# Two of the five rounds that split the last layer's input are made by GpSimd instead of ScalarE and VectorE

## Chip, cores, metric

One Trainium2 chip, all 8 cores. The batch of 128 graphs is shared out, 16 graphs to a core; each core runs the same program on its own graphs and the cores don't talk to each other. The metric is the device time in microseconds of the slowest core, for one execution of the whole program.

## What is computed

Four graph layers follow each other, each with a residual and a LayerNorm, on x of 128 graphs x 128 nodes x 256 features and an adjacency matrix of 128 x 128 for each graph. The change lies in what feeds layer 3:

```python
x = layernorm(x + L0_attention(x, ...))     # 8 heads, softmax plus adjacency terms
x = layernorm(x + L1_sage(x, adj, W))
x = layernorm(x + L2_diffusion(x, adj, ...))
# layer 3
Wh = x @ W
e = leaky_relu(Wh @ a1 + (Wh @ a2).T, 0.2)
attention = softmax(where(adj > 0.5, e, NEG_INF), axis=1)
x = layernorm(x + elu(attention @ Wh))
```

## The kernel before

`program` writes one queue of instructions for each engine. Each layer has a method for each engine that does one stage of one graph, and the slots of the layers are interleaved by a loop: in slot s, layer 3 works on g = s - 32, layer 2 on g = s - 16, layer 1 on g = s. With 16 graphs to a core (`G`), layer 2's tail lies beside layer 3's head. The order on each engine is thus written out ahead; semaphores hold the engines to each other. Where a slot has parts of two layers, layer 3's come first.

**Feed.** The matrix products of layers 1 to 3 take x as a sum of two float16 halves, turned so that features lie on partitions. `Feed` makes this in rounds of two graphs: `round` is ScalarE's copy of x (two graphs, 128x512) to float16, the high half (L996); `rest` is VectorE's subtraction x - high, the low half (L1003); `turn` is SyncE's transposing transfer of both halves (L1017) into one of four blocks. The halves have two buffers, picked by the parity of the round, and a buffer is free again when its transfer has landed (`fed`). TensorE's `project` waits on `fed`. Rounds 0 to 7 are layer 1's, 8 to 15 layer 2's, 16 to 23 layer 3's. `AHEAD` is 3, so the last five, 19 to 23, are made in layer 3's slots g = 0, 2, 4, 6 and 8: on ScalarE at the head of the slot, before `slope` (leaky relu, L1581), on VectorE near the end of the slot, between `statistics` (L907) and `variance` (L911). Round k is first read by TensorE in the slot four later than the one in which it is made.

**Layer 3 on the engines.** For graph g, VectorE scales the score columns (`column`, L1632), takes max(h, 0) + x (`above_zero`, L1638), the row maxima (`largest`, L1647), the scaled product (`share`, L1653) and LayerNorm's statistics. ScalarE makes the leaky relu, the exponential part of elu (`below_zero`, L1587 and L1591), the softmax exponentials (L1597) and LayerNorm's result for some graphs (L932). GpSimd has, in `Layer3.gpsimd`: the roots of the variances for two graphs at a time (`Norm.root`, L918, L920, L926), LayerNorm's result for every even graph below 12 (L1557), and the sum of elu's two parts (`add_halves`, L1575), which the statistics of that graph wait for. In slot g, GpSimd has the root of graphs g-5 and g-4 if g is odd, then the even graph's result, then `add_halves(g-2)`, and then layer 2's part of the slot.

In layer 3's slot 3, layer 2's part is the root of its own last two graphs, 14 and 15, whose results ScalarE makes in slots 4 and 5. The last VectorE sum of layer 2 (L1383, graph 15) lies in slot 2, behind round 20's subtraction; `add_halves(0)` waits for it.

Of the kernel before, what the change touches and what calls it, by code (L numbers as in the profile page):

```python
# [19 lines left out]
ALU = mybir.AluOpType  # L20
# [26 lines left out]
def wait(eng, sem, count):  # L47

    if count > 0:
        eng.wait_ge(sem, count)  # L50


class Chain:


    def __init__(self, eng, sem):
        self.eng, self.sem, self.n = eng, sem, 0
# [74 lines left out]
class Spread:  # L132
# [10 lines left out]
    def turn(self, pe, run, columns):  # L143

        wait(pe, self.read, run)
        for i in range(columns.shape[1]):
            last = self.nc.tensor.transpose(self.bank[:, BANK // 2 + 128 * i:BANK // 2 + 128 * (i + 1)],
                                            columns[:, i:i + 1].to_broadcast([128, 128]), self.ident[:])
        last.then_inc(self.turned, 1)
# [80 lines left out]
class Layer0:  # L230
# [167 lines left out]
    def gpsimd(self, pool, g):  # L398
        m, r = divmod(g, 2)
        if r == 0 and m + 1 < PAIRS_OF_GRAPHS:  # L400
            self.make_gate(pool, m + 1)
        if r == 1 and m + 1 < PAIRS_OF_GRAPHS:
            self.add_bias(pool, m + 1)
        if g >= 1:
            self.root(pool, g - 1)
# [477 lines left out]
def there(g):  # L883
    return 0 <= g < G
# [58 lines left out]
class Feed:  # L943
# [8 lines left out]
    BESIDE = {0: 5, 2: 6, 4: 7, 10: 8, 12: 9, 14: 10}  # L952
    LAST = 3 * PAIRS_OF_GRAPHS

    def __init__(self, nc, mem, sh, bank, layer0, norm):
        self.nc, self.sh, self.layer0, self.norm = nc, sh, layer0, norm
        layer0.feed = self

        self.halves = [mem.sb(f"halves{p}", [N, 2, 2, D], F16) for p in range(2)]
        self.turned = [half[:, part].rearrange("p k (c n) -> p (k c) n", n=N) for half in (layer0.w_hi, layer0.w_lo) for part in (Q, K)]  # L960

        self.turned_first = [layer0.xt[:, k].rearrange("p k n -> p (k n)").bitcast(F16).rearrange("p (c n) -> p c n", n=N) for k in range(self.FIRST)]
        self.hi_done, self.lo_done = map(mem.sem, "x_hi x_lo".split())
        self.fed = [mem.sem(f"x_fed{p}") for p in range(2)]

        self.projected = []
# [14 lines left out]
        return self.turned_first[k] if k < self.FIRST else self.turned[k % self.BUFFERS]  # L981

    def copy_hi(self, act, k):
        if k > 0:
            self.round(act, k + self.AHEAD - 1)

    def copy_lo(self, dve, k):
        if k > 0:
            self.rest(dve, k + self.AHEAD - 1)

    def round(self, act, k):
        if k >= self.LAST:
            return
        nodes = self.nodes(act, k)
        wait(act, self.fed[k % 2], 16 * (k // 2))
        self.nc.scalar.copy(self.halves[k % 2][:, :, 0, :], nodes).then_inc(self.hi_done, 1)  # L996

    def rest(self, dve, k):
        if k >= self.LAST:
            return  # L1000
        nodes = self.nodes(dve, k)
        dve.wait_ge(self.hi_done, k + 1)
        self.nc.vector.tensor_tensor(self.halves[k % 2][:, :, 1, :], nodes, self.halves[k % 2][:, :, 0, :], ALU.subtract).then_inc(self.lo_done, 1)  # L1003

    def turn(self, sp, k):
        sp.wait_ge(self.lo_done, k + 1)
        if k < self.FIRST:
            if k < WHOLE:
                sp.wait_ge(self.layer0.proj_done, 1 + PIECE_ORDER.index((k, V1)))
            else:  # L1010
                sp.wait_ge(self.layer0.xt_lo_done, k - WHOLE + 1)
        elif k < self.FIRST + self.BUFFERS:
            sp.wait_ge(self.layer0.proj_done, 1 + PIECE_ORDER.index((PAIRS_OF_GRAPHS - 1, KB)))
        else:
            layer, pair = divmod(k - self.BUFFERS, PAIRS_OF_GRAPHS)
            sp.wait_ge(self.projected[layer], 2 * pair + 2)
        sp.dma_start_transpose(self.block(k), self.halves[k % 2][:].rearrange("p i h d -> p (i h d)")).then_inc(self.fed[k % 2], 16)  # L1017
# [427 lines left out]
class Layer3:  # L1445
# [100 lines left out]
    def gpsimd(self, pool, g):  # L1546
        nc, n, norm = self.nc, self.FIRST + g, self.norm
        if there(g - 4):
            old = g - 4
            if old >= G - 2:  # L1550
                norm.root(pool, n - 4, 1, shifted=old < G - 1)
            elif old % 2 == 1:
                norm.root(pool, n - 4, 2)
                if old < self.ENDING:
                    i = (n - 5) % Norm.DEPTH
                    pool.drain()
                    nc.gpsimd.tensor_scalar(self.sh.x[:, old - 1, :], norm.y[i][:], norm.rstd[:, i:i + 1], norm.shift[:, i:i + 1], ALU.mult,  # L1557
                                            ALU.add).then_inc(self.even_done, 1)
        if there(g - 2) and g - 2 < G - 2:
            self.add_halves(pool, nc.gpsimd, g - 2)  # L1560

    def add_halves(self, eng, ops, g):

        n, norm = self.FIRST + g, self.norm
        eng.wait_ge(self.eh_done, g + 1)
        if g < Norm.DEPTH:
            norm.free(eng, n)
        elif g % 2 == 0:
            eng.wait_ge(self.even_done, (g - Norm.DEPTH) // 2 + 1)
        else:  # L1570
            eng.wait_ge(norm.ln_done, self.FIRST + (g - Norm.DEPTH) // 2 + 1)
        if g == 0:
            eng.wait_ge(norm.y_done, n)
        eng.wait_ge(self.pos_done, g + 1)
        ops.tensor_tensor(norm.y[n % Norm.DEPTH][:], self.e_h[g % 2], self.pos[g % 2], ALU.add).then_inc(norm.y_done, 1)  # L1575
# [334 lines left out]
```

## Time and profile before

| | us |
|---|---|
| median of three timed executions | 286.14 |
| lowest | 286.13 |
| the profiled execution | 285.96 |
| span of its slowest core (core 6), first to last instruction | 284.2 |
| spans of all cores | 282.9 to 284.2 |

The span is what the profile's clock shows; some 1.8 us of the device time lie around it. One of the three executions took 310.43 us and is a disturbed one; the other two are within 0.01 us. Times of the trace are in microseconds from the start of core 6's span. Layer 3 begins at about 238 us.

### The profile page before, as it was taken

The numbers are of one execution on the slowest core, as the hardware profiler recorded it, in microseconds if no ns is written. First come the engines' busy times: TensorE is split into PE (matmuls) and PEld (weight loads), VectorE is DVE, ScalarE is ACT, GpSimd is POOL, SyncE is SP. The second block draws the span as 40 slices with busy tenths as digits, with TensorE's granted clock in tenths as the row PEclk, the third lists the DMA queues.
The fourth block names the chain that finished last, engine by engine and source line by source line (L and its number), as shares of the span: only waits on it lengthen the run. The fifth ranks groups of instructions, "written<-read, shape, count | busy, mean of one in ns | idle before, by whom it ended". The sixth has DMA issues, their size and how long they took to land.

```text
span 284.1 us, 6167 instructions; the slowest of 8 cores (282.9 to 284.2 us)
## 1 busy us (share of the span) xinstructions
PE 262.6 (92%) x1852; PEld 190.8 (67%) x1852; DVE 227.2 (80%) x685; ACT 215.4 (76%) x653; POOL 145.9 (51%) x281
## 2 busy tenths in 40 slices
PE   6989999999999999999999999999999999767860
PEld 5858778777777778777866665555676667545640
DVE  0366988798878997887798669996789999989883
ACT  1278869778789788887898645799778886887864
POOL 1131630732805848045088576547566556276874
PEclk9999999999999999999999999999999999999996
DMA  5899999100000000000034415034411222313313
GB/s 156 243 154 303 185 209 326 77 0 2 1 3 0 2 1 2 0 2 1 3 74 28 86 37 77 0 76 91 58 37 38 40 41 49 63 38 61 126 64 123
DMA packets 32257, 20.46 MB, mean 72 GB/s; under 512 B 26336, under 2 KB 28768, under 8 KB 31840
## 3 DMA queue, kind: packets, MB, share of 16 engines
q1 hardware_dynamic: 32224, 20.06, 31.4%
q8 instruction: 15, 0.25, 0.4%
q14 instruction: 18, 0.15, 0.2%
HBM read 11.67 MB, written 2.10 MB: 48 GB/s over the span
## 4 chain that ended last, share of the span: by engine, by line
issue 33%; POOLq 21%; POOL 17%; PE 13%; DMA 6%; DVE 4%; SPq 3%; ACT 2%; ACTq 0%; DVEq 0%
PE bank L88 8%; DMA s_x<-in_x 6%; POOLq L372 4%; POOLq L924 4%; POOLq L370 3%; POOLq L358 3%; POOL n_shift L926 3%; POOL a_xb L339 2%; PE bank L1429 2%; POOL n_y L1575 2%; POOL a_w_raw L1543 2%; PE bank L1439 2%; POOLq L354 2%; POOLq L374 2%; POOL s_x L375 2%
## 5 line engine op out<-in xcount | busy, mean ns | idle before, releaser
L446 ACT ACTIVATE bank<-bank,a_negmax 128x128 f32<-128x128 f32 x128 | 43.9, 349 | 7.5 <-DVE a_negmax L577 7.5
L589 DVE SCALAR_TENSOR_TENSOR a_prob<-bank,a_weight,a_gate 128x128 f32<-128x128 f32 x128 | 36.0, 344 | 1.1
L353 POOL TENSOR_TENSOR a_gate<-a_exp_adj,s_adj 128x256 f32<-128x256 f32 x8 | 5.8, 728 | 59.8 <-ACT a_exp_adj L439 59.8
L819 PE MATMUL bank<-a_w_out,a_ctx_t 128*128 128x256 f32 x128 | 30.8, 383 | 0.0
L446 ACT ACTIVATION_READ_ACCUMULATOR bank<-bank,a_negmax 128x1 f32 x128 | 27.7, 217 | 0.0
L88 PE MATMUL bank<-a_xt_hi,a_w_hi 128*128 128x256 f16 x96 | 26.3, 274 | 0.0
L88 PE MATMUL bank<-a_xt_hi,a_w_lo 128*128 128x256 f16 x96 | 26.2, 273 | 0.0
L88 PE MATMUL bank<-a_xt_lo,a_w_hi 128*128 128x256 f16 x96 | 26.2, 273 | 0.0
L577 DVE TENSOR_REDUCE a_negmax<-bank 128x4 f32<-128x512 f32 x32 | 20.6, 685 | 6.7 <-PE bank L781 6.4
L819 PEld LDWEIGHTS bank<-a_w_out,a_ctx_t 128*128 128x128 f32 x128 | 23.5, 193 | 3.1
L932 ACT ACTIVATE s_x<-n_y,n_shift,n_rstd 128x256 f32<-128x256 f32 x41 | 23.9, 591 | 1.1 <-POOL n_shift L926 1.1
L907 DVE BATCH_NORM_STATS2 n_stats<-n_y 128x6 f32<-128x256 f32 x48 | 20.1, 419 | 1.1 <-POOL n_y L1575 0.7
L1003 DVE TENSOR_TENSOR f_halves<-s_x,f_halves 128x512 f16<-128x512 f32 x24 | 17.5, 734 | 4.0 <-ACT f_halves L996 3.7
L792 PE MATMUL bank<-s_ident,a_prob 128*128 128x128 f32 x128 | 19.4, 274 | 1.1 <-DVE a_prob L589 1.0
L792 PEld LDWEIGHTS bank<-s_ident,a_prob 128*128 128x128 f32 x128 | 15.4, 141 | 6.9 <-issue 2.9
L920 POOL TENSOR_TENSOR n_rstd<-n_veps,s_minus_half 128x2 f32<-128x2 f32 (+1 forms) x25 | 17.7, 708 | 3.7
L454 ACT COPY a_prob_t<-bank 128x512 f32<-128x512 f32 x32 | 18.7, 588 | 0.9 <-PE bank L792 0.9
L1732 PE MATMUL bank<-a_xt,d_e_att 128*128 128x256 f32 x32 | 11.1, 430 | 8.1 <-DVE a_xt L1653 8.1
L1117 ACT ACTIVATE b_xw<-bank,b_w_scale 128x512 f32<-128x512 f32 x16 | 11.0, 688 | 9.9 <-PE bank L88 6.3
L763 PE MATMUL bank<-a_xt,a_w_raw 128*128 128x256 f32 x64 | 17.7, 432 | 0.0
L805 PE MATMUL bank<-a_prob_t,a_v 128*64 128x128 f32 x256 | 17.5, 279 | 0.0
L781 PEld LDWEIGHTS bank<-a_k_t,a_q_t 64*128 64x128 f32 x256 | 17.0, 189 | 0.4
(209 smaller groups left out, 789.1 us busy)
## 6 DMA issues: line engine op xcount, KB each, us to landing
a_xt<-in_xt SPq DMA_DIRECT2D x8, 256.0 KB, 12.5
s_x<-in_x SPq DMA_DIRECT2D x2, 1024.0 KB, 15.8
result<-s_x SPq DMA_DIRECT2D x7, 256.0 KB, 2.1
a_w_raw<-in_w_qkv SPq DMA_DIRECT2D x4, 256.0 KB, 5.0
s_adj_t<-in_adj_t SPq DMA_DIRECT2D x1, 1024.0 KB, 17.0
s_adj<-in_adj SPq DMA_DIRECT2D x1, 768.0 KB, 17.6
a_w_raw<-in_w_qkv SPq DMA_DIRECT2D x1, 512.0 KB, 7.2
a_w_out<-in_w_out SPq DMA_DIRECT2D x1, 512.0 KB, 12.3
```

What stands on the lines that cost most here:

```text
L88: last = nc.tensor.matmul(dst, left[a][kt], right[b][kt], start=i == 0, stop=i == len(passes) - 1)
L446: last = nc.scalar.activation(block, block, ACT.Exp, bias=self.negmax[s][:, c:c + 1], accum_out=self.rowsum[s][:, c:c + 1])
L454: self.nc.scalar.copy(self.prob_t[s][:].rearrange("p c n -> p (c n)"), self.ps_prob_t[s][:]).then_inc(self.turned_sb, 1)
L577: self.nc.vector.tensor_reduce(self.negmax[s][:], self.ps_score[s][:].rearrange("p (c n) -> p c n", c=HEAD_PAIRS), op=ALU.max, axis=AX.X, ...
L589: last = nc.vector.scalar_tensor_tensor(out=self.prob[s][:, c, :], in0=self.ps_score[s][:, c * N:(c + 1) * N], scalar=self.weight[s][:, c: ...
L763: last = nc.tensor.matmul(dst[:, i * 2 * N:(i + 1) * 2 * N], self.w_raw[:, part, kt, columns], x[:, kt, :], start=kt == 0, stop=kt == KT - 1)
L792: last = nc.tensor.transpose(self.ps_prob_t[s][:, c * N:(c + 1) * N], self.prob[s][:, c, :], self.sh.ident[:])
L805: last = nc.tensor.matmul(self.ps_ctx[64 * s:64 * s + 64, c * N:(c + 1) * N], self.v[m % 2][:, gg, first:first + DH], self.prob_t[s][:, c, ...
L819: last = nc.tensor.matmul(self.ps_out[:, 0:D], self.ctx_t[:, c, :], self.w_out[:, c, :], start=c == 0, stop=c == HEAD_PAIRS - 1)
L907: return chain.mark(self.nc.vector.bn_stats(self.stats[n % self.DEPTH][:], self.y[n % self.DEPTH][:]))
L920: root = nc.gpsimd.tensor_tensor(self.rstd[:, columns], self.veps[:, columns], self.sh.minus_half[:, 0:count], ALU.pow)
L932: self.nc.scalar.activation(self.sh.x[:, n % G, :], self.y[i][:], ACT.Identity, bias=self.shift[:, i:i + 1], scale=self.rstd[:, i:i + 1]). ...
```

## The change

Rounds 20 and 22 (slots 2 and 6 of layer 3) are taken from ScalarE and VectorE. In their place GpSimd does the copy, a drain and the subtraction, at the end of its own slot 2 and slot 6, behind `add_halves(0)` and `add_halves(4)`. The low half has a semaphore of its own when it is made there, on which SyncE's transfer waits; the counts of the other rounds leave out the two. Buffers, transfers and what TensorE reads are the same. Both rounds use the same one of the two buffers.

```diff
+    BY_POOL = (20, 22)
...
     def copy_hi(self, act, k):
-        if k > 0:
+        if k > 0 and k + self.AHEAD - 1 not in self.BY_POOL:
             self.round(act, k + self.AHEAD - 1)

     def copy_lo(self, dve, k):
-        if k > 0:
+        if k > 0 and k + self.AHEAD - 1 not in self.BY_POOL:
             self.rest(dve, k + self.AHEAD - 1)
+
+    def others(self, k):
+
+        return k - sum(other < k for other in self.BY_POOL)
+
+    def both(self, pool, k):
+        nodes, half = self.nodes(pool, k), self.halves[k % 2]
+        wait(pool, self.fed[k % 2], 16 * (k // 2))
+        self.nc.gpsimd.tensor_copy(half[:, :, 0, :], nodes)
+        pool.drain()
+        self.nc.gpsimd.tensor_tensor(half[:, :, 1, :], nodes, half[:, :, 0, :], ALU.subtract).then_inc(self.lo_by_pool, 1)
...
-        dve.wait_ge(self.hi_done, k + 1)
+        dve.wait_ge(self.hi_done, self.others(k) + 1)
...
     def turn(self, sp, k):
-        sp.wait_ge(self.lo_done, k + 1)
+        if k in self.BY_POOL:
+            sp.wait_ge(self.lo_by_pool, self.BY_POOL.index(k) + 1)
+        else:
+            sp.wait_ge(self.lo_done, self.others(k) + 1)
...
         if there(g - 2) and g - 2 < G - 2:
             self.add_halves(pool, nc.gpsimd, g - 2)
+        if there(g) and g % 2 == 0 and n // 2 + Feed.AHEAD in Feed.BY_POOL:
+            self.feed.both(pool, n // 2 + Feed.AHEAD)
```

## Rows read from the trace of the kernel before

**Rows 1.** The page: busy time of each engine.
```profile
PE 262.6 (92%) x1852; PEld 190.8 (67%) x1852; DVE 227.2 (80%) x685; ACT 215.4 (76%) x653; POOL 145.9 (51%) x281
```

**Rows 2.** Chain of waits in order of time: start, length, what; 259 to the end.
```profile
259.55 0.73 POOL n_y L1575
...
281.44 0.41 DVE s_x L939
```

**Rows 3.** Busy time by stretch: length, PE, PEld, DVE, ACT, POOL, clock, DMA.
```profile
245.47:256.35 10.88, 7.50 (x48) 5.19 (x45) 9.39 (x34) 8.65 (x27) 6.89 (x15) 1.00 0.26 49
261.01:276.91 15.90, 11.84 (x69) 8.66 (x69) 13.76 (x54) 11.92 (x39) 12.70 (x28) 1.00 0.29 93
```

**Rows 4.** Timeline of GpSimd: start, length, instruction, [idle before, releaser].
```profile
172.17 0.71 POOL L920 TENSOR_TENSOR n_rstd<-n_veps,s_minus_half 128x2 f32<-128x2 f32 x1
173.05 0.75 POOL L926 TENSOR_SCALAR n_shift<-n_mv,n_rstd 128x1 f32<-128x1 f32 x2 [0.17 <-issue]
...
245.47 0.72 POOL L1575 TENSOR_TENSOR n_y<-a_xt 128x256 f32<-128x256 f32 x1 [4.38 <-ACT s_x L932]
247.29 0.73 POOL L1575 TENSOR_TENSOR n_y<-a_xt 128x256 f32<-128x256 f32 x1 [1.10 <-ACT a_xt L1591]
248.11 0.19 POOL L918 TENSOR_SCALAR n_veps<-n_mv 128x2 f32<-128x2 f32 x1
...
249.32 0.50 POOL L926 TENSOR_SCALAR n_shift<-n_mv,n_rstd 128x1 f32<-128x1 f32 x2 [0.17 <-issue]
...
251.23 0.19 POOL L918 TENSOR_SCALAR n_veps<-n_mv 128x2 f32<-128x2 f32 x1 [0.73 <-DVE n_mv L911]
...
254.88 0.73 POOL L1575 TENSOR_TENSOR n_y<-a_xt 128x256 f32<-128x256 f32 x1 [0.51 <-ACT a_xt L1591]
256.35 0.19 POOL L918 TENSOR_SCALAR n_veps<-n_mv 128x2 f32<-128x2 f32 x1 [0.73 <-DVE n_mv L911]
...
258.76 1.52 POOL L1575 TENSOR_TENSOR n_y<-a_xt 128x256 f32<-128x256 f32 x2
261.01 0.19 POOL L918 TENSOR_SCALAR n_veps<-n_mv 128x2 f32<-128x2 f32 x1 [0.73 <-DVE n_mv L911]
```

**Rows 5.** Timeline of VectorE: a subtraction in layer 1, then rounds 20 to 23.
```profile
172.78 0.65 DVE L1003 TENSOR_TENSOR f_halves<-s_x,f_halves 128x512 f16<-128x512 f32 x1
...
244.22 0.68 DVE L1003 TENSOR_TENSOR f_halves<-s_x,f_halves 128x512 f16<-128x512 f32 x1
244.82 0.42 DVE L1383 SCALAR_TENSOR_TENSOR n_y<-c_h,s_x 128x256 f32<-128x256 f32 x1
...
249.89 1.16 DVE L1003 TENSOR_TENSOR f_halves<-s_x,f_halves 128x512 f16<-128x512 f32 x1
...
255.11 1.05 DVE L1003 TENSOR_TENSOR f_halves<-s_x,f_halves 128x512 f16<-128x512 f32 x1
...
259.52 0.43 DVE L907 BATCH_NORM_STATS2 n_stats<-n_y 128x6 f32<-128x256 f32 x1
259.86 0.96 DVE L1003 TENSOR_TENSOR f_halves<-s_x,f_halves 128x512 f16<-128x512 f32 x1
```

**Rows 6.** GpSimd's groups by line and form: xcount, busy us, mean ns, idle before.
```profile
L339 POOL TENSOR_TENSOR a_xb<-s_x,a_b_out 128x512 f32<-128x512 f32 x8 | 10.1, 1267 | 8.4 <-DMA s_x<-in_x 8.4
L1543 POOL TENSOR_SCALAR a_w_raw<-s_adj_t 128x512 bf16<-128x512 f32 x4 | 7.7, 1927 | 0.3
L348 POOL CAST a_mask_rows<-a_mask_rows_u 128x256 f32<-128x256 uint8 x8 | 3.2, 396 | 4.8 <-DMA a_mask_rows_u<-in_nodemask 4.6
L389 POOL TENSOR_SCALAR a_minus_big<-a_mask_u 16x128 bf16<-16x128 uint8 x2 | 0.6, 288 | 0.3 <-issue 0.3
```

**Rows 7.** Timeline of ScalarE: the copy of round 20, the first of two.
```profile
242.22 0.60 ACT L996 CAST f_halves<-s_x 128x512 f16<-128x512 f32 x1
```

**Rows 8.** The tile of the halves, queue of transfers: landing times, 225 to the end.
```profile
DMA to landing us min/median/max: 3.0/3.0/3.1
```

**Rows 9.** Timeline of TensorE: the first product that reads round 20's block.
```profile
252.87 0.27 PE L88 MATMUL bank<-d_w_hi,a_w_hi 128*128 128x258 f16 x1
```

More of the change, by code:

```diff
@@ L962, in __init__ @@
         self.turned_first = [layer0.xt[:, k].rearrange("p k n -> p (k n)").bitcast(F16).rearrange("p (c n) -> p c n", n=N) for k in range(self.FIRST)]
-        self.hi_done, self.lo_done = map(mem.sem, "x_hi x_lo".split())
+        self.hi_done, self.lo_done, self.lo_by_pool = map(mem.sem, "x_hi x_lo x_lo_by_pool".split())
         self.fed = [mem.sem(f"x_fed{p}") for p in range(2)]
```

## Prediction

> **What bounds the kernel now.** I read the page's busy shares first. TensorE leads with 92%, but that is an average over four layers [rows 1]; the change touches only 244 us and later. So the second view was the chain of waits in order of time, in its last 45 us. The reader is to see a handover there: between 236 and 259 us its pieces are VectorE's and ScalarE's; from the GpSimd sum at 259.55 on nearly every piece is GpSimd's or its queue's, up to VectorE's last instruction at 281.44 [rows 2]. The third view, busy time by stretch, says the same: between 245.47 and 256.35 VectorE is busy 9.39 of 10.88 us (86%) and GpSimd 6.89 (63%); between 261.01 and 276.91 GpSimd has 12.70 of 15.90 in work (80%), and the rest is nearly all drains and issue between its own instructions, while TensorE has 11.84 (74%) at full clock [rows 3]. The fourth view, GpSimd's timeline, shows where it really waits for another engine. From its first sum of layer 3 at 245.47 to the root at 256.35 there are four waits, 1.10, 0.73, 0.51 and 0.73 us, in all 3.07 us; before 245.47 it has been idle for 4.38 us; after 256.35 there is one of 0.73 before 261.01 [rows 4], and then none until the ending. So GpSimd has slack ahead of 256 us and none behind it, and the change adds work to GpSimd on the early side of that border. The question is whether the added work fits into the slack.
>
> **What is removed.** ScalarE loses two copies of 0.60 us [rows 7]. VectorE loses two subtractions: round 20's of 0.68 us, of which 0.60 lie between its start and the start of the next instruction, and round 22's of 1.05 us. A subtraction with no GpSimd work beside it takes 0.68, but those at 249.89, 255.11 and 259.86 take 1.16, 1.05 and 0.96 [rows 5], and the one at 255.11 ends 0.55 behind the end of the GpSimd sum that began at 254.88 [rows 4]: it had stood behind that sum. In slot 2 the relief reaches GpSimd at once: layer 2's last sum (244.82) moves to 244.22, and `add_halves(0)`, which waits for it, starts at about 244.87 instead of 245.47. That is 0.60 us gained. Later relief on ScalarE and VectorE brings each slot's inputs sooner (0.6 us from slot 3 on, and in slot 6 up to the length of the copy or of the subtraction there), but GpSimd will be the later one by then, so I count it only as the removal of GpSimd's waits.
>
> **What is added.** Per round: one cast of 128x512 float32 to float16, a drain, one subtraction of 128x512.
> The subtraction: a GpSimd sum of two operands over 128x512 takes 1.267 us [rows 6], the same count of elements. The types differ (float16 for one input and for the output). I take 1.27.
> The cast: not in the trace at this size. A cast over 256 elements to a partition takes 0.396, a one-input operation over 128 takes 0.288 [rows 6]. The difference is 0.108 for 128 elements, so 512 would take 0.396 + 2 x 0.108 = 0.61. If nothing of the 0.396 were fixed it would be 0.79. The dearest one-input row of this size is L1543, 1.93 us with a 16-bit output; it has a comparison in it, and the other row with a 16-bit output (L389) is cheap, so I take 0.61 and keep 1.93 as the upper bound for either instruction.
> Between them a drain: 0.17, the idle time that a dependent pair in a root shows [rows 4]. The waits at the head, met by then (layer 2's results, and the landed transfer two rounds before), about 0.04.
> One round: 0.04 + 0.61 + 0.17 + 1.27 = 2.09 us; two rounds 4.18 us. Bounds: 2.09 at the low end (both rows at face value; neither operation has a row that is cheaper), and 0.04 + 1.93 + 0.17 + 1.93 = 4.07 at the high end.
> The Trainium skill (GPSIMD Engine Reference, 3.1) speaks against moving elementwise work here: about 2.6 cycles an element with two inputs, and at best 1.8 with one, which for 512 elements it gives as 0.77 us. By it the cast would be 0.16 dearer than by my rows and the sum 0.3 us higher; no run here shows the cast yet.
>
> **What lies beside other work.** GpSimd's queue from 245.47 to 256.35 takes in 4.18 us. Against it stand the 3.07 us of waits and the 0.60 of the earlier start. But a wait that vanishes leaves behind the gap of a satisfied one: the root at 248.11 began 0.09 after the sum of 0.73 from 247.29 had ended [rows 4]. Four such gaps are 0.3 us. So 4.18 - 3.07 - 0.60 + 0.3 = 0.8 us late at the root of graphs 2 and 3 (256.35 becomes 257.2).
> To this comes a collision. Round 21's subtraction on VectorE moves 0.6 earlier, to about 249.3, and layer 2's last root, delayed by the first added round from 248.11 to about 248.6, now lies beside it. In layer 1 the same pair is seen: the root's 0.71 us instruction at 172.17 does not slow the subtraction at 172.78 (0.65), but the two shifts at 173.05 take 0.75 together, where they take 0.50 alone, at 249.32 [rows 4, 5]. I take +0.2 on GpSimd. ScalarE waits for that root to make layer 2's graph 14; `slope(5)` stands behind it on ScalarE, and VectorE's `largest(5)` waits for that, which eats part of VectorE's first gain. It costs nothing further as long as GpSimd is the later one.
> The Trainium skill (SBUF — State Buffer, "Who interferes with whom") has VectorE with two SBUF inputs and a reading GpSimd instruction shut each other out for the whole instruction, whoever starts first. By it round 21's subtraction would stand behind the root's 0.7 us instruction too, and the shifts behind it: up to 0.4 instead of my 0.2. The stalls of 1.16, 1.05 and 0.96 agree with it, the pair in layer 1 does not [rows 4, 5].
> The added subtraction itself meets no VectorE instruction with two operands from SBUF: those are L1003, which is gone in these two slots, and L1383 and the weights' work, which lie before it.
>
> **Behind 256.35.** The root is 1.0 late, hence `add_halves(5)` too. VectorE's statistics of graph 5 wait for it: before they began at 259.52, right as that sum ended [rows 4, 5]. Then come round 23's subtraction, which stands behind `add_halves(6)`, and the variance, for which the root at 261.01 waits. This whole piece hangs on `add_halves(5)` and moves with it, so the 0.73 us wait ahead of 261.01 does not take up the delay; it stays. From there GpSimd has no waits up to the ending, and in the ending the chain is GpSimd's too. The delay reaches the end whole.
>
> **Transfers.** SyncE's transfer of round 20 starts at 247.8 instead of 244.9 and lands 3.0 to 3.1 behind its start, at 250.9; TensorE reads it first at 252.87, at the earliest some 0.5 sooner after the change: a margin of 1.5 or so. Round 22's starts at 257.2 and lands at 260.3, the same four slots before its reader as round 20 and 1.0 later than now: a margin as large or larger [rows 5, 8, 9]. Both are hidden. Round 21's and 23's queue behind them and are not held up: their subtractions end 2 us and more later. If that margin were gone, TensorE and with it the slot would slip by what is missing.
>
> **Sum.** 0.8 + 0.2 = +1.0 us. Profiled execution: 285.96 + 1.0 = 286.96. The median of the runs shown is 0.18 above that execution, so 287.1 us.
>
> **The rivals.**
> *Dear GpSimd conversions (slower).* Place: the two added rounds, in front of `add_halves(1)` and of the root of graphs 2 and 3. Each us more in a round costs 2 us at the end, as no slack is left. With the cast at 1.93: +1.32 x 2, so 286.14 + 1.0 + 2.6 = 289.8. With both at 1.93: +1.98 x 2, 291.1. It decides for slower by over 2% (5.7 us) only from (5.7 - 1.0)/2 = 2.35 us above my round, 4.44 us, beyond both bounds. For: no row has this form. Against: three rows lie on one line of cost.
> *The slack holds it (no slower, or faster).* GpSimd's rounds fit if two take at most 3.07 + 0.60 - 0.5 = 3.2 us, 1.6 each; or if GpSimd's sums can start yet earlier by ScalarE's relief. Then the end stays at 286.2. If GpSimd were not last at all before 259, the two subtractions and copies would be a gain on the chain: 0.6 from slot 2 and about 0.6 from slot 6, giving 285.0. For: the chain runs over VectorE and ScalarE up to 259, and VectorE is at 86% there [rows 3]. Against: the subtraction alone has a row of 1.27, the cast one of 0.40 at half the size, 1.84 with the drain.
> *A late transfer.* Round 20 lands after TensorE wants it, if the round takes 1.5 us more. This adds at most that 1.5: about 288.6.
>
> **Chances.** Forecast (286.7 to 287.7, GpSimd late by its own queue) 0.60. Slack holds it: 0.20, of which 0.08 for 285.0 to 285.8. Dear conversions: 0.15, mostly between 287.7 and 290. Late transfer 0.05. The range leaves out the far ends of both: 285.9 to 288.9. What can be told from no change in this kernel is taken as 2%, 5.7 us. Faster by more 0.01, slower by more 0.03, same 0.96.
>
> **What would show it.** The added cast and subtraction on GpSimd at about 245.7 and 255.1, at 0.6 and 1.27 us, with no wait of GpSimd between 245 and 257 over 0.2 us; the first sum at 244.9; the root of graphs 2 and 3 at about 257.3; GpSimd's period of about 4.0 us for two graphs behind it unchanged, and the wait of 0.73 still ahead of the next root. The forecast is wrong if the cast is over 0.9 or under 0.5, if that wait of 0.73 shrinks, if VectorE is still last in slots 5 to 7, or if TensorE is seen waiting for a transfer.

## The result and the profile after

| | before | after |
|---|---|---|
| median, us | 286.63 (6 executions) | 288.10 (6 executions, 287.68 to 288.45) |
| ratio of after to before, 95% interval | | 1.0064 [1.0051, 1.0078] |
| profiled execution, us | 285.96 | 287.99 |
| span of its slowest core, us | 284.2 (core 6) | 285.8 (core 0) |
| mean granted TensorE clock, by core | 0.990 to 0.992 | 0.980 to 0.983 |

The ratio leaves disturbed executions out, so it is the number to use: 0.0064 of 286.3 is 1.8 us slower. That is slower by under 2%, as was forecast, and 0.8 us more than forecast.

The first thing to see is in the list of cores: the clock has fallen on every core, in every core's record of this execution.

The trace after is of core 0, whose layer 3 starts 0.10 us later within its span than core 6's before (round 19's subtraction on VectorE starts at 239.29 against 239.19). GpSimd's timeline, answering to [rows 4] (start, length, instruction, idle time before it and what ended it; `add_halves` is now L1593, the added cast L1000, the added subtraction L1002; lines of VectorE and TensorE have moved too, `above_zero` to L1656 and the feed's subtraction to L1016):

```profile
244.98 0.73 POOL L1593 TENSOR_TENSOR n_y<-a_xt 128x256 f32<-128x256 f32 x1 [3.78 <-DVE n_y L1399]
245.66 0.61 POOL L1000 CAST f_halves<-s_x 128x512 f16<-128x512 f32 x1
246.41 1.16 POOL L1002 TENSOR_TENSOR f_halves<-s_x,f_halves 128x512 f16<-128x512 f32 x1
247.53 0.72 POOL L1593 TENSOR_TENSOR n_y<-a_xt 128x256 f32<-128x256 f32 x1
...
249.55 1.04 POOL L926 TENSOR_SCALAR n_shift<-n_mv,n_rstd 128x1 f32<-128x1 f32 x2 [0.17 <-issue]
...
255.14 0.61 POOL L1000 CAST f_halves<-s_x 128x512 f16<-128x512 f32 x1
255.89 1.16 POOL L1002 TENSOR_TENSOR f_halves<-s_x,f_halves 128x512 f16<-128x512 f32 x1
257.14 0.19 POOL L918 TENSOR_SCALAR n_veps<-n_mv 128x2 f32<-128x2 f32 x1
...
259.56 1.40 POOL L1593 TENSOR_TENSOR n_y<-a_xt 128x256 f32<-128x256 f32 x2
261.69 0.19 POOL L918 TENSOR_SCALAR n_veps<-n_mv 128x2 f32<-128x2 f32 x1 [0.73 <-DVE n_mv L911]
...
265.42 0.73 POOL L1593 TENSOR_TENSOR n_y<-a_xt 128x256 f32<-128x256 f32 x1 [0.58 <-ACT a_xt L1609]
...
269.83 0.72 POOL L1593 TENSOR_TENSOR n_y<-a_xt 128x256 f32<-128x256 f32 x1 [0.46 <-ACT a_xt L1609]
```

Up to 261.69 this is the course that was forecast, with smaller delays: the first sum 0.59 earlier (244.98 - 0.10 against 245.47), the four waits of [rows 4] gone, the root of graphs 2 and 3 at 257.14 against 256.35 + 0.10, so 0.69 late, and the root of graphs 4 and 5, behind a wait of 0.73 as before, 0.58 late (261.69 against 261.01 + 0.10). Then come two waits that were not there, 0.58 and 0.46 us. GpSimd waits for ScalarE's part of elu in slots in which it was the bound before. The two roots behind these waits start at 266.24 and 270.64, against 265.04 and 269.02 before, so 1.10 and 1.52 late; the waits cost 0.94 us, and with the 0.58 and the 0.10 of the later start that makes the 1.6 us by which core 0's end is late.

What was slow there is on TensorE. Its timeline after, around the waiting:

```profile
259.67 0.22 PE L1737 MATMUL bank<-a_w_raw,d_ident 128*128 128x128 bf16 x1
261.75 0.49 PE L1739 MATMUL bank<-s_ident,d_s_col 128*128 128x128 f32 x2 [1.87 <-DVE d_s_col L1650]
262.79 1.22 PE L1750 MATMUL bank<-a_xt,d_e_att 128*128 128x256 f32 x2 [0.55 <-DVE a_xt L1671]
...
264.24 0.64 PE L88 MATMUL bank<-d_w_hi,a_w_lo 128*128 128x258 f16 x2
...
266.56 0.39 PE L88 MATMUL bank<-d_w_hi,a_w_lo 128*128 128x258 f16 x2
267.73 0.70 PE L1750 MATMUL bank<-a_xt,d_e_att 128*128 128x256 f32 x2 [0.23 <-DVE a_xt L1671]
```

Before, the same place had hardly a gap (core 6; L1719 and L1721 are L1737 and L1739 above):

```profile
260.73 0.22 PE L1719 MATMUL bank<-a_w_raw,d_ident 128*128 128x128 bf16 x1
261.08 0.49 PE L1721 MATMUL bank<-s_ident,d_s_col 128*128 128x128 f32 x2
```

The same product takes 1.22 us at 262.79 and 0.70 at 267.73, the same pair of split products 0.64 at 264.24 and 0.39 at 266.56. Busy time by stretch of core 0 after (length, PE, PEld, DVE, ACT, POOL, granted clock, DMA):

```profile
259.00:261.00 2.00, 0.89 (x8) 0.58 (x6) 0.69 (x2) 0.73 (x2) 1.92 (x3) 1.00 0.39 68
261.00:263.00 2.00, 0.69 (x3) 0.51 (x4) 2.00 (x8) 0.90 (x3) 0.99 (x3) 0.91 0.13 27
263.00:265.00 2.00, 2.00 (x8) 1.31 (x9) 1.30 (x7) 0.99 (x5) 1.64 (x4) 0.50 1.11 292
265.00:267.00 2.00, 2.00 (x13) 1.70 (x12) 1.27 (x7) 1.47 (x6) 1.34 (x3) 0.73 0.23 75
```

The order of things is this. GpSimd is full from 259 to 261 (1.92 of 2.00), VectorE and ScalarE have little to do there (0.69, 0.73) and TensorE idles; behind that the granted clock is 0.50, the lower level of 1.2 GHz, until about 266, and TensorE, busy throughout, becomes the bound. VectorE's wait that passes the delay on is in its timeline after:

```profile
260.31 0.43 DVE L907 BATCH_NORM_STATS2 n_stats<-n_y 128x6 f32<-128x256 f32 x1 [1.89 <-POOL n_y L1593]
260.65 0.85 DVE L1016 TENSOR_TENSOR f_halves<-s_x,f_halves 128x512 f16<-128x512 f32 x1
```

Before, these statistics started as the sum ended, with VectorE just arriving [rows 5]. After, VectorE is there 1.89 us early, since it has lost its two subtractions, while GpSimd is late. The score columns of graph 10, for which TensorE waits, stand behind these statistics in VectorE's queue. So the relief on VectorE and ScalarE did not only fail to pay here: it made the idle time longer. TensorE's gap grew from 0.13 us (260.95 to 261.08) to 1.87; its product behind the gap starts 0.57 later than before (261.75 against 261.08 + 0.10), and its work ahead of the gap ends 1.16 earlier (259.89 against 260.95 + 0.10).

Theory: a queue on GpSimd that is some 0.6 us too long, and on top of it a fall of TensorE's clock that the waiting causes. From the root of graphs 4 and 5 to that of graphs 8 and 9 are 8.95 us on core 0 (261.69 to 270.64) against 8.01 before, so 0.9 us more. On the other cores it is 0.8 to 1.7 us more, and most, 1.6 to 1.7, on cores 2, 3 and 6, where the clock stayed low longest (some 6.8 us, against some 3.4 on the other five). Core 6 after:

```profile
262.00:264.00 2.00, 1.96 (x7) 1.34 (x8) 1.30 (x7) 1.02 (x5) 1.66 (x4) 0.50 1.08 282
264.00:266.00 2.00, 2.00 (x9) 1.49 (x8) 1.05 (x4) 1.69 (x6) 1.18 (x4) 0.50 0.29 110
266.00:268.00 2.00, 2.00 (x12) 1.59 (x10) 1.75 (x7) 1.24 (x5) 1.64 (x5) 0.57 0.35 131
```

The rival: the queue alone, the two new waits having another cause. A second question is whether moved work costs by its amount or by its place.

### The profile page after: what moved, and what is told of

It is laid out like the page before. It is cut to its first block, busy times and chain, and to the rows that moved or that the text cites. A ratio compares the mean times of both kernels' runs of the same rounds, so it can differ in the third digit from the quotient of the medians.

```text
span 285.8 us, 6167 instructions; the slowest of 8 cores (284.8 to 285.8 us)
## 1 busy us (share of the span) xinstructions
PE 263.7 (92%) x1852; PEld 191.8 (67%) x1852; DVE 225.3 (79%) x683; ACT 214.5 (75%) x651; POOL 149.3 (52%) x285
## 4 chain that ended last, share of the span: by engine, by line
issue 34%; POOLq 21%; POOL 17%; PE 15%; DMA 4%; DVE 4%; SPq 4%; ACT 0%; DVEq 0%; ACTq 0%
PE bank L88 9%; DMA s_x<-in_x 4%; POOLq L372 4%; POOLq L924 4%; POOLq L370 3%; POOLq L358 3%; POOL n_shift L926 3%; POOL a_xb L339 2%; PE bank L1445 2%; POOL a_w_raw L1559 2%; PE bank L1455 2%; POOLq L919 2%; POOLq L354 2%; POOLq L374 2%; POOL s_x L375 2%
## 5 line engine op out<-in xcount | busy, mean ns | idle before, releaser
L1750 PE MATMUL bank<-a_xt,d_e_att 128*128 128x256 f32 x32 | 11.7, 449 | 7.6 <-DVE a_xt L1671 7.6
L1016 DVE TENSOR_TENSOR f_halves<-s_x,f_halves 128x512 f16<-128x512 f32 x22 | 15.1, 695 | 4.0 <-ACT f_halves L1009 3.7
```

## Experiments

All were timed in turns with the kernel before on the same chip, and all ratios are against it; its median there was 286.1 to 286.3 us. They ran on two chips, so kernels are compared with each other by their ratios.

### The clock taken out of the change

```diff
             nc.tensor.matmul(self.ps_s[1 - p][:, 0:N], self.ident[:], self.penalty[:, g + 1, :], start=True, stop=False)
+            if g == 9:
+                for _ in range(7):
+                    nc.tensor.matmul(self.ps_w[g % 4][:, 384:384 + N], self.sh.ident[:], self.sh.ident[:], start=True, stop=True)
             pe.wait_ge(self.s_done, g + 2)
```

> The change as it is, plus seven products of the identity with itself on TensorE (into columns of a bank that nothing reads) in slot 9, ahead of its wait for the score columns of graph 10. They stand where TensorE idled for 1.87 us in the changed kernel, at 259.9 to 261.75. Theory 'clock': the GpSimd queue makes the kernel only some 0.6 us later by itself (root of graphs 4 and 5 at 261.69 against 261.01 + 0.10 for the other start of the layer), and the other 1.0 to 1.1 us come from TensorE's granted clock of 0.50 at 263 to 266, which followed that idle time. Then no stretch behind 260 us shows 0.50 until the ending, all cores have a mean clock of about 0.988 to 0.99, and the time is before + 0.5 to 0.9 us, about 1.0 us less than the change. Theory 'queue alone' (the waits of GpSimd at 265.4 and 269.8 have another cause than the clock): the time stays at before + 1.8 us, or grows with the added products.

Measured: 286.91 us, ratio 1.0027 [1.0013, 1.0040], so +0.8 us; the change had +1.8. The products filled the idle time and the clock stayed up. TensorE's timeline of this kernel (its profiled core 5 starts layer 3 nearly 1 us later than core 0 above), then busy time by stretch:

```profile
260.68 1.78 PE L1740 MATMUL bank<-s_ident 128*128 128x128 f32 x14
262.71 0.49 PE L1742 MATMUL bank<-s_ident,d_s_col 128*128 128x128 f32 x2 [0.25 <-DVE d_s_col L1650]
```
```profile
261.00:263.00 2.00, 1.75 (x16) 1.56 (x14) 1.74 (x7) 0.00 (x0) 1.12 (x4) 1.00 0.26 57
263.00:265.00 2.00, 1.45 (x11) 1.03 (x11) 1.83 (x9) 1.50 (x6) 1.64 (x4) 1.00 0.73 152
```

GpSimd's timeline of the same core has the delay at the root of graphs 4 and 5 as in the change, and none of the two new waits:

```profile
245.93 0.72 POOL L1593 TENSOR_TENSOR n_y<-a_xt 128x256 f32<-128x256 f32 x1 [3.77 <-DVE n_y L1399]
...
262.64 0.19 POOL L918 TENSOR_SCALAR n_veps<-n_mv 128x2 f32<-128x2 f32 x1 [0.73 <-DVE n_mv L911]
...
266.68 0.19 POOL L918 TENSOR_SCALAR n_veps<-n_mv 128x2 f32<-128x2 f32 x1
```

From the first sum to the root at 262.64 are 16.71 us, exactly the 16.71 of the change (261.69 - 244.98), and 15.54 before [rows 4], from which the start that is 0.59 earlier is to be taken: 0.58 late in both. From that root to the next are 4.04 us, against 4.55 in the change (266.24 - 261.69) with the slow clock. In its twelve executions no core has a mean clock under 0.988. Nothing but useless work was added and the kernel became 1.1 us faster (1.0064 against 1.0027; by the two intervals, between 0.5 and 1.6). The theory of the clock stands; the queue alone makes +0.8.

### Half of the change, twice

```diff
-    BY_POOL = (20, 22)
+    BY_POOL = (22,)
```

> Only round 22 is made by GpSimd, round 20 stays on ScalarE and VectorE. Half of the added work and half of the relief. Theory 'slack': the added round of 1.9 us stands behind add_halves(4) at 255.6, where GpSimd has only the 0.73 us wait ahead of the root at 256.35, and the 0.6 us of early start from round 20 is gone; the root comes about 1.2 us late, VectorE waits longer for it, TensorE idles as long as in the change or longer and loses its clock: before + 2.0 to 2.6 us, no less than the whole change (+1.8). Theory 'each round costs its half': before + 0.9 us.

Measured: 288.54 us, ratio 1.0079 [1.0061, 1.0098], +2.3 us. Half of the moved work costs no less than all of it. The size was as expected, the way to it not quite: the root of graphs 2 and 3 came 0.76 late (11.64 us behind the first sum against 10.88) and not 1.2, that of graphs 4 and 5 0.64, and more went to the clock. TensorE's gap is as long as in the change, 1.90 us on this core, so it comes of round 22 alone. Busy time by stretch of its core 6:

```profile
260.00:262.00 2.00, 0.44 (x2) 0.30 (x2) 1.89 (x7) 0.13 (x1) 1.12 (x4) 0.98 0.00 0
262.00:264.00 2.00, 1.45 (x5) 0.95 (x5) 1.30 (x6) 1.31 (x5) 1.64 (x5) 0.50 0.79 173
264.00:266.00 2.00, 2.00 (x11) 1.61 (x9) 1.60 (x7) 1.65 (x6) 1.37 (x2) 0.50 0.59 220
266.00:268.00 2.00, 2.00 (x10) 1.33 (x9) 1.36 (x5) 1.14 (x5) 1.45 (x5) 0.50 0.35 131
```

The other half:

```diff
-    BY_POOL = (20, 22)
+    BY_POOL = (20,)
```

> Only round 20 is made by GpSimd. Theory 'slack': its 1.9 us fit into GpSimd's waits of 1.10, 0.73, 0.51 and 0.73 us and the start that is 0.6 us earlier; nothing is late at the root of graphs 2 and 3, VectorE and ScalarE are up to 0.6 us earlier there, no clock is lost: before - 0.6 to - 0.2 us, faster than both kernels. Theory 'each round costs its half': before + 0.9 us.

Measured: 285.79 us, ratio 0.9985 [0.9975, 0.9994], 0.4 us faster than before. GpSimd's root of graphs 2 and 3 again has its wait in front, which means that the queue was not the later one:

```profile
245.03 0.72 POOL L1593 TENSOR_TENSOR n_y<-a_xt 128x256 f32<-128x256 f32 x1 [3.78 <-DVE n_y L1399]
...
255.97 0.19 POOL L918 TENSOR_SCALAR n_veps<-n_mv 128x2 f32<-128x2 f32 x1 [0.73 <-DVE n_mv L911]
```

It comes 10.94 us behind the first sum, against 10.88 before [rows 4], with a first sum that is 0.6 earlier. So the added 1.8 us of round 20 fit into the waits and the earlier start, and all of the loss is round 22's.

### Half of the change with the clock taken out

`BY_POOL = (22,)` and the seven products of the first experiment.

> Round 22 alone on GpSimd, with the seven filling products on TensorE in slot 9. With round 22 alone the time was before + 2.3 us; measured from the first sum of layer 3 the root of graphs 4 and 5 came at 16.19 us against 15.54 before, 0.65 later, and the last root between 1.8 and 2.8 later, with a granted clock of 0.50 in between. Theory 'clock': only the 0.65 stays, before + 0.6 to 0.9 us. Theory 'queue': before + 2.3 us or more.

Measured: 287.05 us, ratio 1.0028 [1.0015, 1.0041], +0.8 us. The clock was 1.00 in every stretch of 2 us from 252 to 268. Of the 2.3 us that round 22 alone costs, 1.5 are the clock's (1.0079 against 1.0028).

### As much work moved, earlier

```diff
-    BY_POOL = (20, 22)
+    BY_POOL = (19, 20)
```

> Rounds 19 and 20 are made by GpSimd instead of 20 and 22: as much work moved as in the change, but both rounds ahead of where GpSimd's queue is full. Round 19 lies in slot 0, before the 4.38 us in which GpSimd waited ahead of 245.47. Theory 'slack': before - 1.2 to - 0.5 us. Theory 'the moved work costs what it costs, wherever': before + 1.0 to + 1.8 us.

Measured: 285.09 us, ratio 0.9964 [0.9950, 0.9977]: 1.0 us faster than before and 2.8 faster than the change, with the same count of instructions on each engine. Round 19 goes into the idle time ahead of GpSimd's first sum (4.38 us before [rows 4], 2.42 in this kernel). The place decides, not the amount.

### One more, where the queue is full

```diff
-    BY_POOL = (20, 22)
+    BY_POOL = (19, 20, 21)
```

> Rounds 19, 20 and 21 on GpSimd. Against rounds 19 and 20 (before - 1.0 us) round 21 adds 1.9 us in slot 4, where GpSimd's queue is without a wait up to the one of 0.73 us ahead of the root of graphs 2 and 3. Theory 'slack': that root comes about 1.2 us later than with two rounds; VectorE waits for GpSimd, and the end is later than with two: before + 0 to + 1.5 us, the upper part if TensorE idles long enough for its clock to fall. Theory 'VectorE and ScalarE are the bound there, their relief pays': before - 1.5 us or less.

Measured: 286.52 us, ratio 1.0013 [0.9999, 1.0027]; 1.4 us slower than with rounds 19 and 20. The root of graphs 2 and 3 comes 12.24 us behind the first sum (256.69 - 244.45) instead of 10.78, and the clock falls here too, only sooner: core 0's busy time by stretch, and its TensorE:

```profile
254.00:256.00 2.00, 0.79 (x8) 0.49 (x6) 0.68 (x2) 0.74 (x2) 1.92 (x3) 0.97 0.31 57
256.00:258.00 2.00, 0.99 (x3) 0.70 (x4) 2.00 (x8) 0.90 (x3) 0.99 (x3) 0.50 0.12 26
258.00:260.00 2.00, 2.00 (x8) 1.32 (x9) 1.30 (x7) 1.51 (x6) 1.64 (x4) 0.50 0.60 113
```
```profile
256.76 0.80 PE L1739 MATMUL bank<-s_ident,d_s_col 128*128 128x128 f32 x2 [1.98 <-DVE d_s_col L1650]
```

### What holds the wait of 0.73 us ahead of a root

```diff
+        if there(g - 3):
+            chain.settle(statistics)
+            norm.variance(n - 3)
         if there(g) and p == 0:
             self.feed.copy_lo(dve, n // 2 + 1)
-        if there(g - 3):
-            chain.settle(statistics)
-            norm.variance(n - 3)
```

The swap was made in the kernel before, and in the one with rounds 19 and 20 on GpSimd.

> The kernel before with nothing but the same swap (variance ahead of the subtraction on VectorE). The root at 261.01, from where GpSimd has no waits, comes earlier by what is left of the 0.73 us: before - 0.6 to - 0.1 us. No effect if the wait has another cause.

> Rounds 19 and 20 on GpSimd, and on VectorE the variance of layer 3 is ahead of the feed's subtraction in each even slot instead of behind it. It tests the step that the wait of 0.73 us ahead of a root hangs on that subtraction, which stands behind add_halves. If so, the waits ahead of the roots (two of them left, at 10.78 and 15.45 us behind the first sum) shrink, and where GpSimd is last the end follows: before - 2.0 to - 1.2 us, thus up to 1.0 better than rounds 19 and 20 alone. If the subtraction still takes the shared port first, the root's first instruction is held until it ends, and only 0.1 to 0.2 is won: before - 1.3 to - 1.1. If the wait has another cause: no change against rounds 19 and 20, before - 1.0.

Measured: in the kernel before 285.89 us, ratio 0.9992 [0.9981, 1.0003], not told from no change by its time, though from the root of graphs 6 and 7 on its roots come 0.2 us sooner behind the first sum on every core (19.34 to 19.38 against 19.55 to 19.57); in the other 285.16 us, ratio 0.9962 [0.9948, 0.9976], against 0.9964 without the swap: the same. But the wait did go. GpSimd's timeline of the second kernel (core 2), then VectorE's:

```profile
254.34 0.55 POOL L918 TENSOR_SCALAR n_veps<-n_mv 128x2 f32<-128x2 f32 x1
...
258.16 0.73 POOL L1593 TENSOR_TENSOR n_y<-a_xt 128x256 f32<-128x256 f32 x1 [0.32 <-ACT a_xt L1609]
258.98 0.51 POOL L918 TENSOR_SCALAR n_veps<-n_mv 128x2 f32<-128x2 f32 x1
...
262.76 0.73 POOL L1593 TENSOR_TENSOR n_y<-a_xt 128x256 f32<-128x256 f32 x1 [0.31 <-ACT a_xt L1609]
```
```profile
254.16 0.67 DVE L1016 TENSOR_TENSOR f_halves<-s_x,f_halves 128x512 f16<-128x512 f32 x1
```

The wait of 0.73 is gone from both roots, so it did hang on the subtraction in front of the variance. Part of it comes back as length: the root's first instruction takes 0.55 instead of 0.19, to 254.89, just behind the end of the subtraction at 254.83 that had started first. The rest comes back as waits for ScalarE of 0.32 and 0.31, and from the root of graphs 6 and 7 on the kernel is where it was (19.52 us behind the first sum against 19.47 without the swap). GpSimd is the last there only by little; ScalarE is next. The kernel before behaves alike: its roots' first instruction takes 0.51, and its waits for ScalarE are 0.77, 0.33 and 0.33. That is why the swap brings 0.2 us there and nothing here, where the wait was 0.73 long.

## Why the prediction was right or wrong, step by step

**GpSimd has slack ahead of 256 us and none behind it: right, and shown.** Round 20 alone gains 0.4 us, round 22 alone loses 2.3.

**The price of a round: right for the cast, too high for the subtraction.** The cast took 0.61 us, as extrapolated; the subtraction 1.16, not 1.27. From the start of the first sum to the next one are 2.55 us (244.98 to 247.53), and two such sums without work between them stand 0.76 apart (1.52 for two in [rows 4]), so a round costs 1.8 us, not 2.09. The figure of the Trainium skill (GPSIMD Engine Reference, 3.1) that would make the cast 0.77 is not borne out by the row, 0.61.

**The earlier start of 0.60: right**, 0.59.

**The collision: found, but sized too low.** The two shifts behind the root took 1.04 us, not 0.75; alone they take 0.50 [rows 4], and so they do in the same place (249.02) in the kernel with three rounds, where VectorE's subtraction is gone. So 0.5 us instead of 0.2. Round 21's subtraction, next to them, took 0.67 and was not held up:

```profile
249.63 0.67 DVE L1016 TENSOR_TENSOR f_halves<-s_x,f_halves 128x512 f16<-128x512 f32 x1
```

The two lay beside each other longer than their model in layer 1: this subtraction ends 0.75 us behind the shifts' start (250.30 against 249.55), that one 0.38 (173.43 against 173.05). And that the root's 0.71 us instruction does not slow a subtraction was read from an overlap of 0.10 us only (172.78 to 172.88). Together with the shorter rounds: 0.69 late at the root of graphs 2 and 3 instead of 1.0.

**The 0.73 us wait stays, because it hangs on `add_halves(5)`: right.** It is 0.73 in the change too, and the swap showed on what it hangs.

**"The delay reaches the end whole", with nothing added: wrong, and this is the step that failed.** The queue's delay was sized at 1.0 and was 0.58 at the root of graphs 4 and 5; with a steady clock it gives +0.8 us of device time. The other 1.0 us of the 1.8 is TensorE's clock, a term that the sum did not have. My sum treated VectorE's and ScalarE's time ahead of GpSimd as free. It was free for them, but it is also the time in which TensorE gets nothing to do; 1.87 us of that, and the clock was at 0.50 for some 3.4 us on core 0 and some 6.8 on three others. The profile before had the hint: TensorE is idle for a quarter of the time behind 261 and still has its full clock [rows 3], so the clock held as long as the slots came evenly. Among the signs that I listed, none looked at the clock; the one on GpSimd's period, about 4.0 us for two graphs and unchanged, is where it showed: 4.55 and then 4.40 us.

**Transfers: right.** No product of TensorE waits for one; the only waits in slots 8 to 10 are for VectorE.

**The rivals.** Dear conversions: fell, the rows above. The slack holds it: true of round 20 and of 19 and 20, not of the change. Late transfer: fell. A slower clock was not among the rivals.

So the side was right and the range of 285.9 to 288.9 held the time, but 288.1 lies outside the 286.7 to 287.7 in which I put 0.60. Two errors stand in the sum and partly cancel: the queue's +1.0 was +0.8, and +1.0 for the clock was missing. That the range held the time is in part luck: the part above 287.7 was there for dear conversions and a late transfer, and neither came.

## What to carry to other kernels

Price moved work by where it lands in the receiving engine's queue: two rounds of 1.8 us each gained 1.0 us in slots 0 and 2 and lost 1.8 us in slots 2 and 6. Where a delay on one engine makes the others wait at the same time, ask what TensorE does in that time; here an idle stretch of 1.9 us cost more through the clock (1.1 us, and 1.5 with round 22 alone) than the delay itself (0.8), and seven useless products in it won that back. Read the granted clock by core and by stretch first when a small change costs more than its queue explains.

## What the runs showed of the hardware that was not expected

An idle time of 1.87 us on TensorE, behind four microseconds in which it was busy for 3.11 (256 to 260), was followed by a granted clock of 0.50 (1.2 GHz) on core 0; the other cores of that execution had idle times of 1.86 to 1.89 us there and the same fall, and so had those of the kernel with round 22 alone (1.90 to 1.91) and of the one with three rounds (1.97 to 1.99). The same products took 1.22 against 0.70 us and 0.64 against 0.39. The fall does not hit all cores alike: in six executions of the change each core has a mean clock of 0.980 to 0.983 or, on six occasions, 0.988, and the cores with 0.988 have spans of 283.2 to 283.8 us, where the others mostly have 284.5 to 286.6. The Trainium skill (TensorE: Matmul & The Clock Gate, Part 1) says that a gate passes half of the clock's pulses or all of them, by how busy the array has been recently; the trace agrees, with 0.50 behind the gap and 1.00 with the gap filled. What decides that a core escapes, or how long its clock stays low, was not tried.
